# Lookup leaves in one array, and three of a piece's four first-level picks as one instruction

## The chip, the cores and the metric

The kernel runs on all 8 cores of one Trainium2 chip, each core on its own share of the queries. The metric is the device time of one execution in microseconds (us), that of the slowest core. The granted clock is the share of TensorE's full clock that the chip allowed.

## What is computed

Two transformer layers on x of shape 2 x 1024 x 256, in float32. Cut to what matters:

```python
x = x + L0_attn(layernorm(x), ...)        # causal differential attention, 8 heads of 32, two score maps each
x = x + L0_ffn(layernorm(x), ...)         # silu(gate) * up, hidden width 1024
x = x + L1_attn(layernorm(x), memory)     # 3 retrieval steps over 256 memory rows, 8 heads of 128, entmax weights
x = x + L1_ffn(layernorm(x), lut, gate_idx, up_idx, down_idx)

# L1_ffn
def _ghost_linear(x, idx, lut):           # lut has 16 entries, idx holds 0 to 15
    w = lut[idx]
    return einsum('bsh,oh->bso', x, w)
gate, up = _ghost_linear(x, gate_idx, lut), _ghost_linear(x, up_idx, lut)   # 688 x 256 each
return _ghost_linear(silu(gate) * up, down_idx, lut)                        # 256 x 688
```

## The kernel before, in words

A core owns 256 queries of one batch, two tiles (t = 0, 1) of 128. Five kinds of work run interleaved: the context (`Context`, stream p: normalising all 1024 tokens in pairs of tiles, projecting keys, queries and values), the memory keys and values (stream m), the attention of tile t (`Attention`, streams a0 and a1), for each tile a stream x0 or x1 (first feed-forward, the ends of the retrieval, second feed-forward), for each tile a stream r0 or r1 (the retrieval: three steps; in each, scores, a start threshold, three evaluations of a threshold search with ScalarE's relus at L1161, VectorE's statistics at L1180 and short vector steps on VectorE and POOL, then the weights), and the lookup (`LutWeights`, stream l).

The lookup turns 4288 indices per partition into weights, in 8 pieces of 536. For a piece n, VectorE takes the four bits of the index (`dve_bit`, L599, 536 elements each). POOL (`pool_leaf`, L619) and ScalarE (`act_leaf`, L625) write eight leaves from bit 0: leaf k holds entry 2k or 2k + 1 of the table. For piece 0 POOL writes all eight, for each later piece each writes four. Leaf 0 lies in the index array itself, where the weights are to end up; leaves 1 to 7 are buffers that every piece uses anew. VectorE then picks (`dve_pick`, L628 to L640): at level 1 it copies leaf 1 over 0, 3 over 2, 5 over 4 and 7 over 6 where bit 1 is set (COPY_PREDICATED, L639), at level 2 leaf 2 over 0 and 6 over 4 by bit 2, at level 3 leaf 4 over 0 by bit 3. A short BATCH_NORM_STATS2 on a spare tile (L637) stands ahead of each level. A level waits until the one before is done. Bits and leaves of the next piece wait, by the semaphore `pick_done` and the count that `picked(n, k)` gives, until the picks that read their buffer are done. The second feed-forward waits for all picks of all pieces.

What sets the order: each stream has its parts in order for each engine, and `INTERLEAVED` (L1302) is a string for each engine that says from which stream the next part is taken ("p*13 a0 p*2" is thirteen parts of the context, one of attention tile 0, two of the context). Each engine runs its queue strictly in that order, so a part that waits holds up all behind it. The loads are issued by SP in one fixed order (L211) and do not change.

Parts that the prediction speaks of: `rstd i` is POOL's pair L273 and L275; `normalise i` is L288; y_maps is written at L765 by `dve_turn` (attention, one head group); `norm` of x0 and x1 writes norm_x (L861 or L956), which TensorE turns (L868, L962); r0's and r1's threshold steps on POOL are L1216 to L1228 and the step L1234 after them; L887 is the up-projection of a feed-forward.

## Time and profile before

| | us |
|---|---|
| median of 2 runs | 246.41 (245.62 and 247.2) |
| the profiled execution | 245.91 |
| its span, slowest core (core 7) | 244.1 |
| spans of the 8 cores | 242.3 to 244.1 |
| mean granted clock of the 8 cores | 0.901 to 0.916 |

The rows below are of core 7. Times in them count from the first instruction of the span. A row of a timeline with "x3" is three instructions merged, and the time covers all three; records of neighbouring instructions on one engine overlap a little. PE is TensorE (PEld its weight loads), DVE is VectorE, ACT is ScalarE. "[0.76 <-DVE y_maps L765]" says that the engine stood idle for 0.76 us before the row, until VectorE's y_maps was written.

### The profile page before, as it was taken

The numbers are of one execution on the slowest core, as the hardware profiler recorded it, in microseconds if no ns is written. First come the engines' busy times: TensorE is split into PE (matmuls) and PEld (weight loads), VectorE is DVE, ScalarE is ACT, GpSimd is POOL, SyncE is SP. The second block draws the span as 40 slices with busy tenths as digits, with TensorE's granted clock in tenths as the row PEclk, the third lists the DMA queues.
The fourth block names the chain that finished last, engine by engine and source line by source line (L and its number), as shares of the span: only waits on it lengthen the run. The fifth ranks groups of instructions, "written<-read, shape, count | busy, mean of one in ns | idle before, by whom it ended". The sixth has DMA issues, their size and how long they took to land.

```text
span 244.1 us, 4196 instructions; the slowest of 8 cores (242.3 to 244.1 us)
## 1 busy us (share of the span) xinstructions
PE 193.2 (79%) x1436; PEld 162.3 (66%) x1436; DVE 188.9 (77%) x523; ACT 169.2 (69%) x336; POOL 71.2 (29%) x163
## 2 busy tenths in 40 slices
PE   7878989998999899895899303989104999499995
PEld 7666767865778578694879103978103998489783
DVE  1789696899899688897989899998998687760211
ACT  2148675799999756675888789978599798566010
POOL 2717952094484534134131112021112101210100
PEclk9999997999999999999799755899855799679999
DMA  5999993000000000000000000000000000000000
GB/s 114 289 284 359 332 323 130 0 1 3 3 0 3 1 3 0 0 3 0 0 3 3 0 0 0 0 0 4 0 1 1 0 3 0 0 1 3 0 21 21
DMA packets 3477, 11.65 MB, mean 48 GB/s; under 512 B 384, under 2 KB 1024, under 8 KB 2688
## 3 DMA queue, kind: packets, MB, share of 16 engines
q1 hardware_dynamic: 3456, 11.39, 14.9%
q8 instruction: 11, 0.18, 0.3%
q14 instruction: 10, 0.08, 0.1%
HBM read 11.12 MB, written 0.26 MB: 47 GB/s over the span
## 4 chain that ended last, share of the span: by engine, by line
PE 47%; DVE 24%; ACT 15%; POOL 7%; issue 4%; DMA 3%; SPq 1%; POOLq 0%; DVEq 0%; ACTq 0%
PE banks L887 11%; ACT r_over L1161 10%; PE banks L734 6%; DVE r_stats L1180 6%; PE banks L910 5%; PE banks L1101 5%; PE banks L1288 4%; PE banks L1119 4%; PE banks L704 3%; DMA X<-in_x_own 3%; DVE r_top L1128 3%; PE banks L1087 2%; POOL lut_leaf L619 2%; DVE lut_leaf L639 2%; PE banks L494 1%
## 5 line engine op out<-in xcount | busy, mean ns | idle before, releaser
L1161 ACT ACTIVATE r_over<-r_scores,r_nt 128x256 f32<-128x256 f32 x132 | 54.5, 498 | 5.6 <-POOL r_nt L1228 2.1
L619 POOL TENSOR_SCALAR lut_leaf<-lut_bit,lut_delta,constants 128x536 f32<-128x536 int32 x28 | 33.1, 1192 | 32.3 <-DVE lut_leaf L639 31.5
L1288 PE MATMUL banks<-ident,r_over 128*128 128x128 f32 x96 | 16.1, 324 | 24.3 <-ACT r_over L1161 24.2
L1180 DVE BATCH_NORM_STATS2 r_stats<-r_over 128x6 f32<-128x512 f32 x48 | 31.1, 686 | 3.1 <-ACT r_over L1161 2.6
L1288 PEld LDWEIGHTS banks<-ident,r_over 128*128 128x128 f32 x96 | 13.4, 167 | 27.6 <-issue 26.9
L1119 PE MATMUL banks<-r_K,r_xi 128*128 128x256 f32 x96 | 24.0, 390 | 5.6 <-ACT r_scores L1151 5.6
L1101 PE MATMUL banks<-r_scores,r_V 128*128 128x128 f32 x192 | 24.1, 285 | 0.0
L1101 PEld LDWEIGHTS banks<-r_scores,r_V 128*128 128x128 f32 x192 | 23.5, 203 | 0.4 <-ACT r_scores L1294 0.4
L639 DVE COPY_PREDICATED lut_leaf<-lut_bit,lut_leaf 128x536 f32<-128x536 int32 x32 | 23.7, 794 | 0.0
L1151 ACT ACTIVATE r_scores<-banks,r_start 128x256 f32<-128x256 f32 x48 | 19.1, 482 | 6.5 <-DVE r_start L1144 6.5
L1119 PEld LDWEIGHTS banks<-r_K,r_xi 128*128 128x128 f32 x96 | 17.5, 193 | 8.6 <-issue 6.7
L625 ACT ACTIVATE lut_leaf<-lut_bit,constants,lut_delta 128x536 f32<-128x536 int32 x28 | 22.2, 829 | 1.0 <-DVE lut_leaf L639 1.0
L717 ACT ACTIVATE probs<-banks 128x1792 f32<-128x1792 f32 (+2 forms) x12 | 17.4, 1449 | 7.6 <-PE banks L708 6.8
L1216 POOL TENSOR_TENSOR r_s_sq<-r_s 128x8 f32<-128x8 f32 x12 | 2.5, 212 | 67.3 <-DVE r_s L1197 67.3
L599 DVE TENSOR_SCALAR lut_bit<-idx 128x536 int32<-128x536 int32 x32 | 16.3, 514 | 6.4 <-ACT lut_leaf L625 3.3
L1128 DVE MAX8 r_top<-banks 128x8 f32<-128x256 f32 x48 | 18.0, 421 | 2.5 <-PE banks L1119 2.2
L734 PE MATMUL banks<-probs,V 128*64 128x256 f32 (+3 forms) x192 | 19.3, 351 | 0.0
L639 DVE COPY_PREDICATED idx<-lut_bit,lut_leaf 128x536 f32<-128x536 int32 x24 | 18.2, 759 | 0.0
L734 PEld LDWEIGHTS banks<-probs,V 128*64 128x64 f32 x192 | 12.7, 147 | 5.2 <-issue 1.4
L1180 DVE BATCH_NORM_STATS2 r_stats<-r_scores 128x6 f32<-128x512 f32 x24 | 15.7, 691 | 0.4 <-ACT r_scores L1151 0.4
L887 PE MATMUL banks<-ffn_norm_T,idx 128*128 128x128 f32 (+1 forms) x96 | 14.4, 313 | 1.1 <-ACT ffn_norm_T L873 1.1
L887 PEld LDWEIGHTS banks<-ffn_norm_T,idx 128*128 128x128 f32 (+1 forms) x96 | 13.1, 213 | 2.6 <-issue 2.1
(158 smaller groups left out, 380.6 us busy)
## 6 DMA issues: line engine op xcount, KB each, us to landing
idx<-in_idx SPq DMA_DIRECT2D x1, 1340.0 KB, 20.2
x_ctx<-in_x_ctx SPq DMA_DIRECT2D x4, 256.0 KB, 5.7
w_gate<-in_w_gate SPq DMA_DIRECT2D x1, 1024.0 KB, 11.8
w_up<-in_w_up SPq DMA_DIRECT2D x1, 1024.0 KB, 13.9
w_down<-in_w_down SPq DMA_DIRECT2D x1, 1024.0 KB, 16.9
r_wq<-in_Wq SPq DMA_DIRECT2D x1, 1024.0 KB, 21.8
r_wo<-in_Wo SPq DMA_DIRECT2D x1, 1024.0 KB, 24.9
idx<-in_idx SPq DMA_DIRECT2D x1, 536.0 KB, 12.8
```

The source lines that it names most:

```text
L619: pool.tensor_scalar(self.leaf_of(n, k), self.bit[0][:, :], self.delta[:, k:k + 1], pairs[:, k, 0:1], ALU.mult, ALU.add)\
L625: act.activation(self.leaf_of(n, k), self.bit[0][:, :], ACT.Identity, scale=self.delta[:, k:k + 1], bias=pairs[:, k, 0:1])\
L639: dve.copy_predicated(self.leaf_of(n, left), self.bit[k][:, :], self.leaf_of(n, left + (1 << k - 1)))\
L734: last = pe.matmul(sums[:, :, P - w:P], g.V[:, kt, HPG * grp + h, :], self.probs[:, number % 2, h, at:at + 2 * w].rearrange("p (s q) -> p ...
L887: last = pe.matmul(self.ps[0:r, self.banks[n % len(self.banks)], (2 * part + j) * P:(2 * part + j + 1) * P], w[:, kc, f * P:f * P + r], se ...
L1101: last = pe.matmul(self.ps[:, self.bank(*use), j * P:(j + 1) * P], self.g.r_V[:, c, h * RD:(h + 1) * RD], self.wT[:, (4 * quad + j) * MC + ...
L1119: last = pe.matmul(self.ps[:, self.bank("scores", s, pair), j * MEM:(j + 1) * MEM], self.xi[:, h, :], self.g.r_K[:, self.heads[h], :], sta ...
L1128: dve.max(out=self.top[:, 2 * pair + j, :], in_=self.ps[:, self.bank("scores", s, pair), j * MEM:(j + 1) * MEM])\
L1151: act.activation(self.S[:, h, :], self.ps[:, self.bank("scores", s, pair), j * MEM:(j + 1) * MEM], ACT.Relu, bias=self.vec["start"][:, h:h ...
L1161: act.activation(self.over[:, h, :], self.S[:, h, :], ACT.Relu, bias=self.vec["nt"][:, h:h + 1]).then_inc(self.act_relu, 1)
L1180: dve.bn_stats(self.stats[k % 2][:, h:h + 2, :].rearrange("p a b -> p (a b)"), over[:, h:h + 2, :].rearrange("p a b -> p b a")).then_inc(s ...
L1288: last = pe.transpose(self.ps[:, self.bank(*use), (h % 2 * MC + c) * P:(h % 2 * MC + c + 1) * P], self.over[:, h, c * P:(c + 1) * P], self ...
```

## The change

Leaves 1 to 7 become one array of 7 x 536 in place of seven buffers of 536. At level 1, the pick into leaf 0 stays an instruction of its own; the picks into leaves 2, 4 and 6 become one instruction over three strided rows, whose mask is bit 1 repeated three times. A piece then counts 5 picks in place of 7. The order strings of all four engines are written anew; each has as many parts as before.

```diff
@@ LutWeights
-    PICKS = LEAVES - 1
+    PICKS = LEAVES // 2 + 1
...
-        self.leaf = [None] + [mem.take(f"lut_leaf{k}", [P, self.PIECE]) for k in range(1, self.LEAVES)]
+        self.leaf = mem.take("lut_leaf", [P, self.LEAVES - 1, self.PIECE])
...
-        return self.leaf[k][:, :] if k else self.out[:, n * self.PIECE:(n + 1) * self.PIECE]
+        return self.leaf[:, k - 1, :] if k else self.out[:, n * self.PIECE:(n + 1) * self.PIECE]
...
-        return n * self.PICKS + self.LEAVES - (self.LEAVES >> k)
+        return n * self.PICKS + (0, 2, 4, 5)[k]
...
         dve.bn_stats(self.spare[:, :], self.delta[:, :])
+        if k == 1:
+            mask = self.bit[1][:, :].unsqueeze(1).to_broadcast([P, 3, self.PIECE])
+            dve.copy_predicated(self.leaf_of(n, 0), self.bit[1][:, :], self.leaf_of(n, 1)).then_inc(self.pick_done, 1)
+            dve.copy_predicated(self.leaf[:, 1:6:2, :], mask, self.leaf[:, 2:7:2, :]).then_inc(self.pick_done, 1)
+            return
         for left in range(0, self.LEAVES, 1 << k):
```

The order strings, cut to where the streams change place most. Spelled out, the stretches that the prediction speaks of are these ("pick 0 1" is piece 0, level 1; "turn 0 0" is tile 0, head group 0 of the attention):

```
VectorE, from units 1 on
  before: mem_moments, masks, lut_differences, sums 2, bit 0 0, units 2, moments 3, lambda_sums, moments 4, normalise 3,
          mem_normalise, bit 0 1, bit 0 2, bit 0 3, normalise 4, lambda, bit 1 0, pick 0 1, bit 1 1, pick 0 2, bit 1 2,
          turn 0 0, pick 0 3, sums 3, sums 4, bit 1 3, units 3, units 4, turn 0 1, bit 2 0, pick 1 1, attn_out 0, ...
  after:  masks, sums 2, mem_moments, units 2, moments 3, lut_differences, lambda_sums, moments 4, normalise 3, bit 0 0,
          normalise 4, mem_normalise, bit 0 1, bit 0 2, sums 3, bit 0 3, lambda, bit 1 0, pick 0 1, turn 0 0, bit 1 1,
          pick 0 2, bit 1 2, pick 0 3, sums 4, units 3, bit 1 3, turn 0 1, bit 2 0, pick 1 1, units 4, ...
POOL, after fill 1
  before: mem_rstd, leaf 0 1, leaf 0 5, rstd 3, leaf 0 3, rstd 4, leaf 0 7, ... leaf 2 2, ffn_moments 0 0, leaf 2 0
  after:  mem_rstd, rstd 3, rstd 4, leaf 0 1, leaf 0 5, leaf 0 3, leaf 0 7, ... leaf 1 0, ffn_moments 0 0, leaf 2 1
TensorE, tile 1's attention beside tile 0's feed-forward
  before: ... down 0, hidden 3, scores 1 1 0, values 1 0 3, down 1, down 2, down 3, turn 1 0, scores 1 1 1
  after:  ... scores 1 1 0, down 0, values 1 0 3, hidden 3, down 1, turn 1 0, down 2, down 3, scores 1 1 1
VectorE, r0's first step beside tile 1's feed-forward (stats k: evaluation k)
  before: sums 0, bit 7 0, denominator, inverse, down 0, pick 6 1, down 1, down 2, rate, stats 1 (two), down 3,
          stats 1 (two), ffn_out, moments 1, squares 1, bit 7 1, sums 1, norm 1, excess, bend, inverse, step, move,
          pick 6 2, stats 2 (two), bit 7 2, stats 2 (two), squares 2, sums 2, denominator, ...
  after:  sums 0, denominator, inverse, pick 6 1, down 0, rate, stats 1 (two), down 1, stats 1, down 2, stats 1,
          squares 1, down 3, sums 1, excess, bend, inverse, step, ffn_out, move, moments 1, bit 7 1, norm 1,
          pick 6 2, stats 2 (four), squares 2, sums 2, bit 7 2, denominator, ...
ScalarE, the same stretch
  before: gate 1, gate 2, relus 1 (three pairs of heads), gate 3, relus 1 (last pair), leaf 7 3, leaf 7 7, norm 1, relus 2 (four)
  after:  gate 1, relus 1 (three), gate 2, relus 1 (last), gate 3, leaf 7 3, leaf 7 7, relus 2 (two), norm 1, relus 2 (two)
POOL, the same stretch
  before: rate, leaf 7 1, leaf 7 5, moments 1, fall, leaf 7 2
  after:  rate, fall, leaf 7 1, moments 1, leaf 7 5, leaf 7 2
```

Further changes in the strings exchange neighbouring parts of r0, r1 and the attention by one or two places. In TensorE's queue the output projection of tile 0's attention also moves from behind memory 2 to behind the last key turn.

## Rows read from the trace of the kernel before

**Rows 1.** The page of the slowest core: span and busy time

```profile
span 244.1 us, 4196 instructions; the slowest of 8 cores (242.3 to 244.1 us)
...
PE 193.2 (79%) x1436; PEld 162.3 (66%) x1436; DVE 188.9 (77%) x523; ACT 169.2 (69%) x336; POOL 71.2 (29%) x163
```

**Rows 2.** Windows by stage; columns: us, busy us (instructions) of PE, PEld, DVE, ACT, POOL, clock, DMA

```profile
60.00:80.00 20.00, 19.82 (x211) 15.65 (x212) 17.24 (x34) 19.39 (x23) 12.31 (x11) 1.00 0.01 2
...
114.00:160.00 46.00, 28.72 (x172) 25.88 (x173) 42.04 (x131) 36.66 (x86) 9.74 (x33) 0.78 0.00 1
160.00:211.00 51.00, 32.61 (x201) 28.45 (x199) 44.16 (x140) 41.93 (x101) 7.03 (x32) 0.82 0.00 1
211.00:220.00 9.00, 8.68 (x52) 8.10 (x53) 5.41 (x16) 6.40 (x17) 0.80 (x4) 0.72 0.00 1
```

**Rows 3.** Chain that ended last, in order of time (start us, us)

```profile
30.67 0.66 DVE idx L639
31.34 1.97 DVE lut_leaf L639 x3
...
117.22 0.66 DVE idx L639
...
154.82 2.39 ACT r_over L1161 x6
...
211.32 8.32 PE banks L887 x48
...
232.48 6.03 PE banks L887 x48
```

**Rows 4.** Groups of instructions by line and shape (count | busy us, mean ns | idle before)

```profile
L619 POOL TENSOR_SCALAR lut_leaf<-lut_bit,lut_delta,constants 128x536 f32<-128x536 int32 x28 | 33.1, 1192 | 32.3 <-DVE lut_leaf L639 31.5 <-DVE lut_bit L599 0.8
L1180 DVE BATCH_NORM_STATS2 r_stats<-r_over 128x6 f32<-128x512 f32 x48 | 31.1, 686 | 3.1 <-ACT r_over L1161 2.6
...
L639 DVE COPY_PREDICATED lut_leaf<-lut_bit,lut_leaf 128x536 f32<-128x536 int32 x32 | 23.7, 794 | 0.0
...
L265 DVE BATCH_NORM_STATS2 p_stats<-x_ctx 128x6 f32<-128x256 f32 x8 | 3.0, 416 | 5.7 <-DMA x_ctx<-in_x_ctx 5.7
...
L397 DVE TENSOR_TENSOR unit<-banks,rroot 128x512 f32<-128x512 f32 x4 | 2.8, 692 | 0.1
```

**Rows 5.** Timeline of DVE (start us, us, line, operation, tiles, count [idle before])

```profile
23.50 1.20 DVE L288 TENSOR_SCALAR x_ctx<-x_ctx,p_mean_var,p_rstd 128x256 f32<-128x256 f32 x2
...
30.16 0.44 DVE L599 TENSOR_SCALAR lut_bit<-idx 128x536 int32<-128x536 int32 x1 [1.96 <-POOL idx L619]
...
36.65 0.42 DVE L765 TENSOR_TENSOR y_maps<-banks,rden 128x256 f32<-128x256 f32 x1
```

**Rows 6.** Timeline of DVE, the first search steps

```profile
107.10 2.06 DVE L639 COPY_PREDICATED lut_leaf<-lut_bit,lut_leaf 128x536 f32<-128x536 int32 x3
...
118.42 1.30 DVE L1180 BATCH_NORM_STATS2 r_stats<-r_over 128x6 f32<-128x512 f32 x2
```

**Rows 7.** Timeline of POOL, piece 0's leaves

```profile
20.42 1.57 POOL L619 TENSOR_SCALAR lut_leaf<-lut_bit,lut_delta,constants 128x536 f32<-128x536 int32 x2 [0.79 <-DVE lut_bit L599]
```

**Rows 8.** Timeline of PE, attention stage

```profile
37.13 0.50 PE L704 MATMUL banks<-qT,kT 32*128 32x128 f32 x8 [1.55 <-DVE y_maps L765]
```

**Rows 9.** Timeline of PE, later

```profile
81.04 1.15 PE L704 MATMUL banks<-qT,kT 32*128 32x256 f32 x16 [0.76 <-DVE y_maps L765]
...
115.75 0.44 PE L962 MATMUL banks<-ident,norm_x 128*128 128x128 f32 x2 [2.80 <-DVE norm_x L956]
```

**Rows 10.** Timeline of ACT, tile 0's first reading of a threshold

```profile
108.02 2.49 ACT L1161 ACTIVATE r_over<-r_scores,r_nt 128x256 f32<-128x256 f32 x6
```

**Rows 11.** Timeline of POOL: a threshold step with no pick beside it

```profile
106.36 0.20 POOL L1225 TENSOR_TENSOR r_nt<-r_num,r_rq 128x8 f32<-128x8 f32 x1
```

**Rows 12.** Timeline of POOL: threshold steps beside the picks of piece 7

```profile
159.05 0.49 POOL L1225 TENSOR_TENSOR r_move<-r_num,r_rq 128x8 f32<-128x8 f32 x1
159.62 0.56 POOL L1228 TENSOR_TENSOR r_nt<-r_nt,r_move 128x8 f32<-128x8 f32 x1
```

More of the change, by code:

```diff
@@ L1303 @@
     "pe":
-        "p*13 a0 p*2 a0*4 p a0*4 m p a0 m*2 a0 m a0 p*3 m*5 x0 a1 x0 a1*3 x0 a1*3 x0*3 a1*2 x0*3 a1*3 x0 a1 r0 a1*4 r0 a1 r0*2 a1*2 "
-        "r0*2 x1*10 r1*4 r0 r1 r0 r1 r0*8 r1*9 r0*2 r1 r0*8 r1*9 r0*2 r1 r0*4 x0*6 r1*6 x1*2 x0*3 x1*7",
+        "p*13 a0 p*2 a0*4 p a0*4 m p a0 m*3 a0 p m p*2 a0 m*4 x0 a1 x0 a1*4 x0 a1*2 x0 a1 x0 a1 x0*2 a1 x0*2 a1*2 x0 a1*2 r0 a1*3 r0 "
+        "a1 r0*2 a1*2 r0*2 x1*10 r1*4 r0 r1 r0*2 r1 r0*7 r1*9 r0*3 r1 r0*7 r1*9 r0*2 r1 r0*4 x0*6 r1*6 x1*2 x0*3 x1*7",
     "act":
[4 rows of a table removed]
[4 rows of a table added]
     "dve":
[4 rows of a table removed]
[4 rows of a table added]
     "pool":
-        "p*5 m l*2 p l p l*12 x0 l*12 x0 l*5 x1 r0*3 l*2 x1 r0 l r0*2 l r1*4 r0*3 r1*2 r0*3 r1*4 r0*3 r1*2 r0*3 r1*3 x0 r1*3 x1",
+        "p*5 m p*2 l*12 x0 l*15 x0 l*5 x1 r0*4 l x1 l*2 r0*2 l r1*4 r0*3 r1*2 r0*3 r1*4 r0*3 r1*2 r0*3 r1*3 x0 r1*3 x1",
 }
```

16 rows, old and new, of the table INTERLEAVED are left out of this document.

## The prediction, made before the changed kernel ran

> **What bounds the kernel now.** I read the page first, then the windows by stage, then the chain of waits, and last the timelines where the change touches the chain. The span is 244.1 us and the profiled execution took 245.91 us, so 1.81 us lie around the span. TensorE is busy 79% and VectorE 77% of it [rows 1]: no single engine bounds the whole. The windows split it. From 60 to 80 us TensorE is busy 19.82 of 20 us: that stage goes by matmuls, and VectorE's picks are off its path except where a matmul waits for VectorE. From 114 to 160 us and from 160 to 211 us TensorE is busy only 28.72 of 46 and 32.61 of 51 us, while VectorE is busy 42.04 of 46 (91%) and 44.16 of 51 (87%) [rows 2]: there two dependent searches, r0 and r1 (one for each tile of queries), share VectorE and ScalarE. The tail after 211 us is matmuls again. The lookup touches the chain in few places: the picks of piece 0 at 30.67 and 31.34 us and the second level of piece 6 at 117.22 us [rows 3].
>
> **The merged picks.** For a piece, level one was four predicated copies of 536 elements; now it is one of 536 and one of 3 x 536 = 1608. Per piece two instructions go, in all 16 of 56 picks, so VectorE should have 507 instructions instead of 523. The three copies that become one take 1.97 us by the chain [rows 3], 0.657 us each from start to start, though one alone is recorded with 0.794 us on the mean [rows 4]; the records overlap. How much of 0.657 us is elements? BATCH_NORM_STATS2 over 512 elements takes 686 ns and over 256 elements 416 ns [rows 4]: 270 ns for 256 elements, 1.055 ns each. At that rate 536 elements are 565 ns, and 92 ns are fixed. The merged copy then moves the engine on by 1608 x 1.055 + 92 = 1788 ns instead of 1970. Gain: 0.18 us a piece, 1.46 us of VectorE's time over 8 pieces.
>
> No row shows a predicated copy with a repeated mask or with three strided rows. Bounds: if nothing of the 0.657 us were fixed, the gain is 0. If the recorded 0.794 us less 0.565 us were all saved, it is 2 x 0.23 = 0.46 us a piece. Below zero: the nearest row with a repeated operand, L397, does 512 elements in 692 ns against 686 ns for 512 elements without one [rows 4], so a penalty of 6 ns is what the rows bear out; a mask that halves the rate would cost 1.7 us a piece. I take 0.18 us.
>
> Of this, only piece 0 lies on the chain. Piece 6's level one at 107.10 us [rows 6] has matmuls beside it; around piece 7's the chain runs through ScalarE, which still has six relus of 2.39 us in all from 154.82 us [rows 3]. I count piece 0 below and 0.1 us for all others, since VectorE is not quite full anywhere. The picked leaves come no earlier relative to their readers otherwise: the counts of the semaphore change (2, 4 and 5 picks after the levels instead of 4, 6 and 7), but each level is still awaited whole, and the leaves were already at consecutive addresses (536 x 4 = 2144 bytes, a multiple of 32), so the array by itself costs and gains nothing.
>
> **The new order, place 1: start of the attention.** Matmuls for the scores wait 1.55 us until 37.13 us for y_maps [rows 8], which VectorE makes at 36.65 us [rows 5], after two levels of piece 0's picks. In the new order that turn of the first head group stands right behind level one. Against this, POOL now does the two statistics steps (rstd 3 and 4) before any leaf of piece 0, and the first bit of piece 0 moved on VectorE behind normalise 3, so the bit waits for the normalisation that starts at 23.50 us and takes 1.20 us [rows 5], and the leaves begin near 24.9 us instead of 20.42. Two leaves take 1.57 us [rows 7], 0.785 each; eight are 6.3 us; I add 1.3 us for the VectorE steps that block POOL meanwhile. They end near 32.5 us, where VectorE used to get them at 30.16 us [rows 5]. Queued behind them on VectorE: bit (0.35), spacer (0.08), copy (0.66), merged copy (1.79), the reciprocal and y_maps (0.65): 3.5 us. That is 36.0 us instead of 37.07. Gain: 1.0 us. Bounds: if the leaves take POOL's mean of 1.192 us each [rows 4], they end at 34.4 us and the step comes 0.9 us late; if nothing blocks them, 31.2 us, and a gain of the whole idle, 1.55 us. What is late next is the same group's attention, on TensorE, so a gain here is kept.
>
> **Place 2: tile 1's first head group.** TensorE turns it, then waits 0.76 us at 81.04 us for y_maps [rows 9]. In the new order the turn stands ahead of two groups of down-projection matmuls, which cover VectorE's part. Gain 0.76 us; bounds 0 and 0.76. Late next is r0's normalisation, which now has a lookup pick and bit ahead of it; in the new order it follows its statistics directly, so I see no new wait.
>
> **Place 3: the first search steps.** ScalarE starts r0's relus of evaluation one at 108.02 us [rows 10], although their threshold is ready at 106.56 us (106.36 + 0.20) [rows 11]: a gate activation stands before them in its queue. In the new order six relus go first. On VectorE, bits and down-projection products are spread behind r0's statistics. Added up from the durations, the statistics of evaluation two, now at 118.42 us [rows 6], should start near 117.0 us, and r1's input, for which TensorE waits 2.80 us until 115.75 us [rows 9], about where it is. So one search gains 1.4 us and the other nothing, and both share a VectorE that is 91% busy. I take 0.5 us; bounds -0.5 (r1 falls behind) and 1.4. The other swaps in the order exchange neighbours whose waits end at the same time; I price them at 0, within 0.5 us either way.
>
> **Sum.** 1.0 + 0.76 + 0.1 + 0.5 = 2.4 us: 245.91 becomes 243.5 us. The profiled execution is 0.5 us below the median of the runs (246.41), so on that scale the forecast is **244.0 us**. By the bounds: -0.9 + 0 + 0 - 0.5 - 0.5 = 1.9 us slower, and 1.55 + 0.76 + 0.3 + 1.4 + 0.5 = 4.5 us faster: 241.9 to 248.3 us before the rivals.
>
> **Rivals.**
> (A) The gains are given back at the next wait and only the merged copies count. For it: the stages after 114 us are two coupled searches with many equal paths. Against it: places 1 and 2 are idle times of TensorE ahead of a stage that TensorE fills. Time: 246.41 - 0.3 = 246.1 us.
> (B) Slower: piece 0's leaves come too late. Place: VectorE in front of level one of piece 0, with the turn of the first head group queued behind. It decides from 33.5 us on (33.5 + 3.5 = 37.0, today's time). For it: leaves average 1.192 us [rows 4], which ends them at 34.4 us. Against it: alone they take 0.785 us [rows 7]. Price 0.9 us and no gain elsewhere: 247.3 us.
> (C) Faster by TensorE's clock. The granted clock is 0.78 and 0.82 of full speed over the two search stages and 0.72 from 211 to 220 us [rows 2], where 48 matmuls of L887 take 8.32 us; the same 48 take 6.03 us later [rows 3]. The clock falls there after idle gaps, between its two levels of 2.4 and 1.2 GHz. If shorter gaps let it stay up in the tail, 2.3 us go, and some 0.7 us in the matmuls before: 244.0 - 3.0 = 241.0 us. Against it: the long gaps (TensorE waits for whole evaluations of the searches) stay.
> (D) The repeated mask halves the rate: 1.7 us a piece, on the path at piece 0 and felt at pieces 6 and 7: 244.0 + 5 = 249 us, or up to 252. Against it: L397 [rows 4].
> (E) The long copy shuts POOL out. A threshold step of POOL takes 0.20 us with no pick beside it [rows 11] and 0.49 and 0.56 us beside the picks of piece 7 [rows 12]. So POOL's steps seem to wait for the copy that runs, and a merged copy is 1.1 us longer. Three short copies let a waiting step in between; one does not. Only pieces 6 and 7 have searches beside them: at most 2 x 1.1 = 2.2 us, if each hits a step on the path; half of it is 1.1 us, so 245.1 us. For the forecast: the step after piece 6's level one feeds only a reciprocal that VectorE does after the copy anyway.
> The Trainium skill, "SBUF — State Buffer", section "Who interferes with whom", says that a VectorE instruction with two SBUF inputs contends with a GpSimd instruction that reads SBUF, and that whoever issued first keeps the shared ports for the whole instruction. By that rule, the trace agrees in the two steps just shown, and the change lengthens the longest hold; it would give (E)'s time.
>
> **How the numbers follow.** Forecast 0.52, A 0.18, B 0.08, C 0.10, D 0.04, E 0.08. The range is 241.0 to 247.3 us: it holds the forecast with its bounds to four parts in five, A, B, E and the edge of C. Two per cent of 246.41 us are 4.9 us, about what a measurement of this kernel can tell from no change. Faster than 241.5 us: most of C and a little of the forecast's end, 0.11. Slower than 251.3 us: half of D and a little of B, 0.03. Within: 0.86.
>
> **What would show it.** Right: VectorE has 507 instructions; eight predicated copies of 128x1608 of about 1.9 us; level one ends near 35.3 us and TensorE's wait at 37 us is under 0.8 us; the wait at 81 us is gone; the statistics of r0's second evaluation start 3 to 4 us earlier in all. Wrong: merged copies above 2.1 us (D); leaves of piece 0 done after 33.5 us (B); POOL's small steps of over 1 us with idle time behind them (E); gaps at 37 and 81 us gone and the start of the search no earlier than 113 us, or earlier but the tail not (A); L887 in the tail near 6 us for both tiles (C).

## The result, and the profile of the changed kernel

The changed kernel takes 252.22 us (median; the runs compared lie from 250.65 to 252.42 us) where the kernel before takes 246.87 us on the same chip. The ratio is 1.0213, with a 95% interval of 1.0185 to 1.024: 2.1% slower, outside the predicted range. Some runs were disturbed by a lower clock on one half of the chip, and only the others are compared, here and below.

The page of the changed kernel's slowest core (core 1; the profiled execution took 251.68 us), for [rows 1], and part 4 of the page, the chain of work that ended last, by engine:

```profile
span 249.9 us, 4180 instructions; the slowest of 8 cores (247.6 to 249.9 us)
...
PE 194.4 (78%) x1436; PEld 159.8 (64%) x1436; DVE 189.1 (76%) x507; ACT 169.5 (68%) x336; POOL 69.4 (28%) x163
...
DVE 45%; PE 26%; ACT 13%; issue 7%; POOL 5%; DMA 3%; SPq 0%; DVEq 0%; POOLq 0%; ACTq 0%
```

The span is 5.8 us longer, with 16 VectorE instructions fewer, as counted, and with the same busy time on every engine within 2 us. So the time is not in the work but between it. In the kernel before, TensorE held 47% of the chain and VectorE 24%; here it is the other way round. Line numbers behind the merged pick are 5 higher than before (L709 is the scores' matmul, L908 the product that makes ffn_hidden, L915 the down-projection).

The windows by stage, for [rows 2]:

```profile
60.00:80.00 20.00, 16.29 (x170) 12.30 (x167) 16.67 (x28) 15.69 (x17) 12.39 (x11) 0.91 0.01 2
114.00:160.00 46.00, 27.18 (x151) 23.00 (x151) 40.19 (x125) 35.30 (x83) 9.84 (x31) 0.78 0.00 1
160.00:211.00 51.00, 35.50 (x227) 30.91 (x226) 44.83 (x137) 42.40 (x101) 6.81 (x30) 0.83 0.00 1
```

The stage from 60 to 80 us, which TensorE filled to 99%, is the one that broke: 16.29 us busy instead of 19.82, and a granted clock of 0.91 instead of 1.00 (more on this below). To see where the rest went, I follow TensorE's first instruction of each step that every kernel has, and the distances between them. "ffn0 t0" is where TensorE turns norm_x for tile 0's first feed-forward (L873; L868 before), "r0 in" and "r1 in" where it turns a search's input (L967; L962 before), "r0 out" the output of r0's last step (L985; L980 before). The start of the first one differs by up to 3 us from core to core of one kernel, so the distances are the better measure. Before is core 7 and after is core 1, the slowest of each.

| start in us | ffn0 t0 | r0 in | ffn0 t1 | r1 in | r0 out | last ffn, t1 |
|---|---|---|---|---|---|---|
| before | 55.77 | 84.06 | 101.11 | 115.75 | 203.52 | 231.48 |
| after | 53.59 | 86.34 | 104.89 | 120.91 | 209.08 | 237.00 |
| after less before | -2.18 | +2.28 | +3.78 | +5.16 | +5.56 | +5.52 |

The changed kernel is 2.2 us ahead at the end of the front, loses 4.5 us until r0's input, 1.5 us more until tile 1's feed-forward, 1.4 us more until r1's input, and next to nothing (0.4 us) in the 90 us of searches behind that.

**How much of this is TensorE's clock.** Two of these numbers hold 1.6 us each that the order of the queues alone does not make. Over the eight cores of the changed kernel the first distance has two values: 31.20 us on five cores, 32.76 to 32.82 us on cores 0, 1 and 5. Only on these three the granted clock fell, from 2.4 to 1.2 GHz for a part of the stretch from 72 to 77 us. Cores 1 and 6, which had been equally busy just before (columns as in [rows 2]):

```profile
68.00:72.00 4.00, 1.89 (x25) 1.19 (x18) 3.97 (x9) 3.97 (x6) 3.98 (x3) 1.00 0.00 0
72.00:76.00 4.00, 4.00 (x32) 3.45 (x32) 3.02 (x6) 0.80 (x2) 0.79 (x1) 0.64 0.00 0
```

```profile
68.00:72.00 4.00, 1.88 (x25) 1.20 (x18) 3.97 (x9) 3.97 (x6) 3.96 (x3) 1.00 0.00 0
72.00:76.00 4.00, 4.00 (x38) 3.14 (x38) 3.02 (x6) 1.72 (x3) 0.79 (x1) 1.00 0.00 0
```

In the kernel before the first distance is 28.28 to 28.30 us on all eight cores. So the new order costs 2.9 us of it at full clock and 4.5 us with the fall. The lead of 2.2 us holds such a fall as well, on the other side: on core 7 before, the clock is 0.58 from 38 to 42 us, where cores 1 and 2 have 1.00. From VectorE's last statistics on the context (L265) to ffn0 t0 that core needs 32.90 us, its neighbours 31.28 to 31.54, and every core of the changed kernel 30.74 to 30.76. At full clock the lead is 0.5 us.

**The front, as predicted (place 1).** VectorE and TensorE, for [rows 5] and [rows 8]; POOL, for [rows 7]:

```profile
31.82 0.44 DVE L599 TENSOR_SCALAR lut_bit<-idx 128x536 int32<-128x536 int32 x1 [1.43 <-POOL idx L619]
...
32.90 1.98 DVE L641 COPY_PREDICATED lut_leaf<-lut_bit,lut_leaf 128x1608 f32<-128x1608 int32 x1
...
35.32 0.42 DVE L770 TENSOR_TENSOR y_maps<-banks,rden 128x256 f32<-128x256 f32 x1
```

```profile
35.80 0.50 PE L709 MATMUL banks<-qT,kT 32*128 32x128 f32 x8 [0.76 <-DVE y_maps L770]
```

```profile
24.70 6.25 POOL L619 TENSOR_SCALAR lut_leaf<-lut_bit,lut_delta,constants 128x536 f32<-128x536 int32 x7
30.94 0.78 POOL L619 TENSOR_SCALAR idx<-lut_bit,lut_delta,constants 128x536 f32<-128x536 int32 x1
```

The leaves of piece 0 end at 31.72 us (I had 32.5), y_maps starts at 35.32 (I had 36.0), TensorE's wait is 0.76 us instead of 1.55. What becomes of this gain is shown by the run with the new front only.

**Where the lead is lost: POOL, 50 to 60 us.** POOL now takes the two steps of `ffn_moments 0 0` ahead of three leaves of piece 2, and the leaves then end late for VectorE:

```profile
51.08 0.66 POOL L860 TENSOR_TENSOR ffn_rstd<-ffn_mean_var,eps 128x1 f32<-128x1 f32 x1 [8.83 <-DVE ffn_mean_var L856]
51.82 0.79 POOL L862 TENSOR_TENSOR ffn_rstd<-ffn_rstd,power 128x1 f32<-128x1 f32 x1
52.60 2.35 POOL L619 TENSOR_SCALAR lut_leaf<-lut_bit,lut_delta,constants 128x536 f32<-128x536 int32 x3
54.94 0.78 POOL L619 TENSOR_SCALAR idx<-lut_bit,lut_delta,constants 128x536 f32<-128x536 int32 x1
```

```profile
55.81 0.44 DVE L599 TENSOR_SCALAR lut_bit<-idx 128x536 int32<-128x536 int32 x1 [2.28 <-POOL idx L619]
...
56.88 1.96 DVE L641 COPY_PREDICATED lut_leaf<-lut_bit,lut_leaf 128x1608 f32<-128x1608 int32 x1
```

```profile
58.94 1.56 ACT L625 ACTIVATE lut_leaf<-lut_bit,constants,lut_delta 128x536 f32<-128x536 int32 x2 [1.30 <-DVE lut_leaf L641]
60.41 1.85 ACT L722 ACTIVATE probs<-banks 128x2048 f32<-128x2048 f32 x1
```

```profile
62.31 0.71 PE L709 MATMUL banks<-qT,kT 32*128 32x256 f32 x8 [1.60 <-ACT probs L722]
```

The reader is to read this from the bottom up. TensorE waits 1.60 us for an exp of ScalarE; the exp stands behind two leaves of piece 3; these wait for the merged copy of piece 2, which VectorE can't start before POOL has written piece 2's leaf 0. Before the change the level-one pick into leaf 0 of pieces 2, 3 and 4 started at 56.10, 65.04 and 73.88 us; here these start at 56.24, 64.96 and 73.90. That the times agree is chance, since core 7 before had its slow clock in front of them. Counted from ffn0 t0, the pick of piece 2 comes 0.32 us behind on every core before and 2.66 us behind on every core here: TensorE comes some 0.5 us earlier, the lookup some 1.8 us later. Lines of the kernel before and of the changed one:

```profile
56.10 0.74 DVE L639 COPY_PREDICATED idx<-lut_bit,lut_leaf 128x536 f32<-128x536 int32 x1
...
65.04 0.75 DVE L639 COPY_PREDICATED idx<-lut_bit,lut_leaf 128x536 f32<-128x536 int32 x1
```

```profile
56.24 0.75 DVE L640 COPY_PREDICATED idx<-lut_bit,lut_leaf 128x536 f32<-128x536 int32 x1
...
64.96 0.75 DVE L640 COPY_PREDICATED idx<-lut_bit,lut_leaf 128x536 f32<-128x536 int32 x1
```

**VectorE, 60 to 80 us.** Two of tile 0's feed-forward products (L908, `down 0` and `down 1`) stand behind piece 3's levels 2 and 3 instead of ahead of them; before, the first was made at 68.13 us:

```profile
70.78 0.73 DVE L644 COPY_PREDICATED idx<-lut_bit,lut_leaf 128x536 f32<-128x536 int32 x1
71.41 0.73 DVE L908 TENSOR_TENSOR ffn_hidden<-ffn_gate,banks 128x256 f32<-128x256 f32 x2
```

```profile
71.87 1.16 PE L892 MATMUL banks<-ffn_norm_T,w_gate 128*128 128x128 f32 x8 [2.11 <-DVE ffn_hidden L908]
```

```profile
76.61 1.88 ACT L722 ACTIVATE probs<-banks 128x2048 f32<-128x2048 f32 x1 [3.81 <-PE banks L709]
```

The third group of gate and up matmuls needs the PSUM bank that the first product reads. So TensorE waits 2.11 us in the middle of its best stage, and ScalarE then 3.81 us for TensorE; on core 2, which has the same wait of TensorE (2.13 us) at full clock, ScalarE's is 2.28 us.

At full clock TensorE's waits add up to the loss. Behind ffn0 t0 it waits 0.60, 0.18 and 0.76 us up to r0's input before (core 2) and 0.60, 1.60 and 2.13 us here (core 2): 2.8 us more, for a distance that grew by 2.9.

**ScalarE, near 85 us.** Three of its leaves of piece 5 stood ahead of an exp (`exp 1 1 1`) whose scores come late; now they stand behind it, and two of them behind r0's input (`norm 0`, L975) as well, so ScalarE waits with nothing to do and writes them later. The last leaf of the piece has also changed places with the next exp:

```profile
84.60 1.88 ACT L722 ACTIVATE probs<-banks 128x2048 f32<-128x2048 f32 x1 [2.36 <-PE banks L709]
86.38 0.82 ACT L625 ACTIVATE lut_leaf<-lut_bit,constants,lut_delta 128x536 f32<-128x536 int32 x1
87.10 0.80 ACT L975 ACTIVATE r_hid_T<-banks,constants 128x128 f32<-128x128 f32 x2
87.79 1.55 ACT L625 ACTIVATE lut_leaf<-lut_bit,constants,lut_delta 128x536 f32<-128x536 int32 x2
89.24 1.66 ACT L722 ACTIVATE probs<-banks 128x1792 f32<-128x1792 f32 x1
90.78 0.83 ACT L625 ACTIVATE lut_leaf<-lut_bit,constants,lut_delta 128x536 f32<-128x536 int32 x1
```

Before the change the three were written from 79.14 us on and the last at 85.24. VectorE's next bit, at 86.20 us before, comes at 91.75. Counted from r0's input that is 2.1 us behind it before and 5.4 us here:

```profile
91.75 0.44 DVE L599 TENSOR_SCALAR lut_bit<-idx 128x536 int32<-128x536 int32 x1 [5.43 <-ACT lut_leaf L625]
```

All of VectorE's queue behind that bit is late, and the end of tile 1's attention with it.

**The first search steps (place 3).** VectorE, POOL and TensorE, for [rows 6], [rows 11] and [rows 9]:

```profile
110.34 2.00 DVE L641 COPY_PREDICATED lut_leaf<-lut_bit,lut_leaf 128x1608 f32<-128x1608 int32 x1
...
116.05 0.41 DVE L908 TENSOR_TENSOR ffn_hidden<-ffn_gate,banks 128x256 f32<-128x256 f32 x1
...
119.95 0.90 DVE L961 TENSOR_SCALAR norm_x<-X,r_mean_var,r_rv 128x256 f32<-128x256 f32 x1 [0.72 <-POOL r_rv L957]
...
122.12 1.89 DVE L1185 BATCH_NORM_STATS2 r_stats<-r_over 128x6 f32<-128x512 f32 x3
```

```profile
110.57 1.85 POOL L1239 TENSOR_SCALAR r_scaled<-r_nt 128x8 f32<-128x8 f32 x1
```

```profile
120.91 0.69 PE L967 MATMUL banks<-ident,norm_x 128*128 128x128 f32 x2 [3.27 <-DVE norm_x L961]
```

Counted from the turn of tile 1's feed-forward (101.11 before, 104.89 here), r0's statistics of evaluation two start after 17.31 us before and 17.23 us here: a gain of 0.1 us, not 1.4. r1's input comes after 14.64 us before and 16.02 us here: 1.4 us lost. Its fourth product (116.05) now stands behind all statistics of r0's evaluation one, and its normalisation follows from that.

### The profile page after: what moved, and what is told of

It is laid out like the page before. It is cut to its first block, busy times and chain, and to the rows that moved or that the text cites. A ratio compares the mean times of both kernels' runs of the same rounds, so it can differ in the third digit from the quotient of the medians.

```text
span 249.9 us, 4180 instructions; the slowest of 8 cores (247.6 to 249.9 us)
## 1 busy us (share of the span) xinstructions
PE 194.4 (78%) x1436; PEld 159.8 (64%) x1436; DVE 189.1 (76%) x507; ACT 169.5 (68%) x336; POOL 69.4 (28%) x163
## 4 chain that ended last, share of the span: by engine, by line
DVE 45%; PE 26%; ACT 13%; issue 7%; POOL 5%; DMA 3%; SPq 0%; DVEq 0%; POOLq 0%; ACTq 0%
DVE r_stats L1185 12%; ACT r_over L1166 7%; DVE lut_leaf L641 5%; PE banks L892 4%; DVE r_top L1133 3%; PE banks L1106 3%; DMA X<-in_x_own 3%; PE banks L1293 3%; PE banks L1092 3%; PE banks L915 2%; PE banks L709 2%; PE banks L344 2%; DVE idx L644 2%; PE banks L1124 2%; PE banks L739 2%
## 5 line engine op out<-in xcount | busy, mean ns | idle before, releaser
L619 POOL TENSOR_SCALAR lut_leaf<-lut_bit,lut_delta,constants 128x536 f32<-128x536 int32 x28 | 30.7, 1104 | 24.1 <-DVE lut_leaf L641 21.0
L1293 PEld LDWEIGHTS banks<-ident,r_over 128*128 128x128 f32 x96 | 12.9, 163 | 28.3 <-issue 27.7
L1106 PE MATMUL banks<-r_scores,r_V 128*128 128x128 f32 x192 | 23.0, 276 | 0.7 <-ACT r_scores L1299 0.7
L1106 PEld LDWEIGHTS banks<-r_scores,r_V 128*128 128x128 f32 x192 | 22.1, 192 | 1.2 <-ACT r_scores L1299 1.2
L739 PE MATMUL banks<-probs,V 128*64 128x256 f32 (+3 forms) x192 | 17.8, 331 | 0.0
L641 DVE COPY_PREDICATED lut_leaf<-lut_bit,lut_leaf 128x1608 f32<-128x1608 int32 x8 | 15.8, 1976 | 0.0
L709 PE MATMUL banks<-qT,kT 32*128 32x256 f32 (+3 forms) x192 | 13.3, 388 | 3.0 <-ACT probs L722 2.2
L892 PE MATMUL banks<-ffn_norm_T,idx 128*128 128x128 f32 (+1 forms) x96 | 13.9, 304 | 1.7 <-ACT ffn_norm_T L878 1.1
L908 DVE TENSOR_TENSOR ffn_hidden<-ffn_gate,banks 128x256 f32<-128x256 f32 (+2 forms) x16 | 5.8, 377 | 12.4 <-ACT ffn_gate L902 12.4
L1114 ACT ACTIVATE r_xi<-banks 128x512 f32<-128x512 f32 x16 | 9.6, 601 | 8.0 <-PE banks L1106 4.5
```

Source lines behind the costliest of these rows:

```text
L619: pool.tensor_scalar(self.leaf_of(n, k), self.bit[0][:, :], self.delta[:, k:k + 1], pairs[:, k, 0:1], ALU.mult, ALU.add)\
L641: dve.copy_predicated(self.leaf[:, 1:6:2, :], mask, self.leaf[:, 2:7:2, :]).then_inc(self.pick_done, 1)
L739: last = pe.matmul(sums[:, :, P - w:P], g.V[:, kt, HPG * grp + h, :], self.probs[:, number % 2, h, at:at + 2 * w].rearrange("p (s q) -> p ...
L892: last = pe.matmul(self.ps[0:r, self.banks[n % len(self.banks)], (2 * part + j) * P:(2 * part + j + 1) * P], w[:, kc, f * P:f * P + r], se ...
L1106: last = pe.matmul(self.ps[:, self.bank(*use), j * P:(j + 1) * P], self.g.r_V[:, c, h * RD:(h + 1) * RD], self.wT[:, (4 * quad + j) * MC + ...
L1293: last = pe.transpose(self.ps[:, self.bank(*use), (h % 2 * MC + c) * P:(h % 2 * MC + c + 1) * P], self.over[:, h, c * P:(c + 1) * P], self ...
```

## The experiments

Where an order changes, the diff shows the stretch of the queue spelled out, as in the section on the change; minus is what the experiment started from. "After" is the changed kernel, "distances" are those between ffn0 t0, r0 in, ffn0 t1 and r1 in on the slowest core: 28.29, 17.05 and 14.64 us before, 32.75, 18.55 and 16.02 us after. The first of these has its value at full clock beside it where a core's clock fell: 31.20 us after.

**Merged picks alone, order of before** (twice)

```diff
     after.py
-    INTERLEAVED as in the changed kernel
+    INTERLEAVED as in the kernel before
```

> The leaf array and the merged copies with the old order of all four engines. Order theory (the new order costs the time, the merged copies cost nothing): 245.5 to 247 us, at most 1 us under the kernel before, since 1.4 us less of VectorE's work lies mostly beside other work. Copy theory (the merged copy holds VectorE and the ports so long that POOL and the searches run late): 250 to 252 us, near the changed kernel.

> The merged copies with the old order once more, for a ratio. In e1 TensorE's inputs came 0.24 to 0.43 us earlier than before all along the run. If that is the whole worth of the merged copies: ratio 0.997 to 1.000. If the 1.4 us that the prediction took off VectorE's work counted in full: 0.994.

Measured: 245.46 us in the first (a single run), 245.26 us in the second, ratio 0.9975 (0.9954 to 0.9997). Distances 28.26, 17.04, 14.64 and 28.26, 17.05, 14.63: those of before to 0.03 us. The merged pick by itself makes nothing slower; by the ratio it gives 0.1 to 1.1 us. The traces show only 0.1 us of that: 31.23 us instead of 31.30 from the last statistics on the context to ffn0 t0 (medians of the cores), and 0.03 us in the distances. The copy, by its line:

```profile
L641 DVE COPY_PREDICATED lut_leaf<-lut_bit,lut_leaf x8: 1958/1974/1985, 31.8 to 152.7; 128x1608 f32<-128x1608 int32 x8
```

**The new order alone, with the four picks of before**

```diff
     before.py
-    INTERLEAVED as in the kernel before
+    INTERLEAVED as in the changed kernel
```

> The new order with the old buffers and four copies at level one. Order theory: 252 to 253.5 us, as slow as the changed kernel or slower by what the merged copies save (up to 1.4 us). Copy theory: 245 to 247 us.

Measured: 252.15 us in a single run; before, measured beside it, took 246.44 us. The whole loss is in the order. One run gives no interval, but 5.7 us is far outside the spread of before there (245.9 to 246.64).

**Merged picks, and the new order only in the front** (context and memory, up to the attention's output projection)

```diff
     after.py, behind the front (attn_out 0 on PE, bit 2 0 on DVE, leaf 0 2 on POOL)
-    INTERLEAVED as in the changed kernel
+    INTERLEAVED as in the kernel before
```

> Merged copies; of the new order only the stretch of context and memory (all four engines, up to the last of memory's parts, some 53 us into the run), the rest as before. Order theory: the trace of the changed kernel is 2.2 us ahead at the turn of the first feed-forward's input (53.59 against 55.77 us), and the loss comes later, so 244 to 246 us; if the picks of later pieces catch up and take the lead back, 246 us. If the front part itself is what costs: 249 us or more.

Measured: 245.18 us, ratio 0.9949 (0.9921 to 0.9976), distances 28.26, 17.05, 14.64. TensorE's wait for y_maps is the 0.76 us of the changed kernel:

```profile
36.38 0.50 PE L709 MATMUL banks<-qT,kT 32*128 32x128 f32 x8 [0.76 <-DVE y_maps L770]
```

This is the lowest median here, below both kernels. Over the merged picks alone place 1 gives nothing that the traces show: y_maps' reader on TensorE comes 12.97 us behind the last statistics on the context instead of 14.18 (14.25 before the change), but ffn0 t0 comes 31.19 us behind them instead of 31.23. The gain of 1.2 us is given back at TensorE's next wait, for VectorE's norm_x, before and here:

```profile
55.77 0.44 PE L868 MATMUL banks<-ident,norm_x 128*128 128x128 f32 x2 [0.62 <-DVE norm_x L861]
```

```profile
54.61 0.44 PE L873 MATMUL banks<-ident,norm_x 128*128 128x128 f32 x2 [1.54 <-DVE norm_x L866]
```

The times, 0.9949 and 0.9975, are 0.6 us apart with intervals that overlap.

**After, with VectorE's two products where they were**

```diff
-    pick 3 2, bit 4 2, pick 3 3, down 0, down 1, bit 4 3
+    down 0, pick 3 2, bit 4 2, pick 3 3, bit 4 3, down 1
```

> The changed kernel with one stretch of VectorE's order as before: the products of the first two hidden blocks of tile 0's feed-forward (down 0 and down 1) ahead of piece 3's level two and piece 4's last bit, instead of behind piece 3's level three. In the changed kernel TensorE waits 2.11 us at 71.87 us for the first product. If this wait carries to the end: 249.5 to 250.5 us. If the next wait takes it over: 252 us.

Measured: 249.63 us (a single run), distances 30.32, 18.56, 16.00. The wait of 2.11 us is gone, and another of 1.04 us has come, for a later product:

```profile
79.54 1.13 PE L915 MATMUL banks<-w_down,ffn_hidden 128*128 128x256 f32 x4 [1.04 <-DVE ffn_hidden L908]
```

The first distance is 30.24 to 30.32 us on all eight cores, and none has a fall of the clock in it. So the edit gives 0.9 us at full clock, about the 1.1 us of waits that it saves, and 2.4 us against the core whose clock fell; the other two distances stay as they were.

**After, with the whole attention stretch in the old order on TensorE, ScalarE and VectorE, POOL as changed**

```diff
     pe, act and dve, from tile 0's feed-forward to the start of the search
-    as in the changed kernel
+    as in the kernel before
```

> The changed kernel with the stretch from the first feed-forward of tile 0 to the start of the searches in the old order on TensorE, ScalarE and VectorE; POOL and the rest as changed. If the loss of 4.5 us between the first feed-forward's input (53.59 us) and r0's input (86.34 us) and the 1.5 us after it come from these three engines: r0's input near 82.5 us and 246 to 247 us. If POOL's order (statistics of the feed-forward ahead of piece 2's leaves) makes it: above 249 us.

Measured: 249.5 us, ratio 1.0131 (1.0078 to 1.0183), distances 31.26, 17.56, 16.01. The first one has a fall of the clock in it, near 64 us, as on three other cores; the four cores without it have 30.02 to 30.06 us. Only 1.2 of 2.9 us come back although three engines have their old queues there. So the first distance is not made by the order of these three alone; POOL is left; a run below tests it.

**After, with ScalarE's `norm 0` behind piece 5's leaves**

```diff
-    exp 1 1 1, leaf 5 3, norm 0, leaf 5 7, leaf 5 6
+    leaf 5 3, leaf 5 7, leaf 5 6, exp 1 1 1, norm 0
```

> The changed kernel with five parts of ScalarE's order as before: leaves 3, 7 and 6 of piece 5, the scores 1 1 1, then norm 0; the change has scores, leaf 3, norm 0, leaves 7 and 6. In the changed kernel VectorE stands 5.43 us for ScalarE's leaves of piece 5, until 91.75 us. If norm 0 in front of the leaves makes that wait and it carries: r0's step at 104.89 us comes 1.5 us earlier and the time is 250 to 251 us. If VectorE has slack there: 252 us.

Measured: 250.14 us, ratio 1.0155 (1.0107 to 1.0202), distances 32.74 (31.17 to 31.19 on the five cores at full clock), 17.30, 15.99. Just the second distance changes, by 1.25 of the 1.5 us that it had lost. VectorE's bit follows r0's input by 4.1 us instead of 5.4, where it was 2.1 before: the rest is the piece's last leaf, which this run leaves behind its exp, and that costs the distance no more than 0.25 us.

**After, with the first search step in the old order**

```diff
     VectorE, then ScalarE, POOL
-    rate, stats 1 (two), down 1, stats 1, down 2, stats 1, squares 1, down 3, ...
+    down 1, down 2, rate, stats 1 (two), down 3, stats 1 (two), ffn_out, moments 1, ...
-    relus 1 (three), gate 2, relus 1 (last), gate 3
+    gate 2, relus 1 (three), gate 3, relus 1 (last)
-    fall, leaf 7 1, moments 1, leaf 7 5
+    leaf 7 1, leaf 7 5, moments 1, fall
```

> The changed kernel with r0's first step beside tile 1's feed-forward in the old order (ScalarE, VectorE, POOL). This is place 3 of the prediction. If the new order loses there, as the distance from tile 1's first input to r1's input says (16.02 us against 14.64 us before): 250.3 to 251.2 us. If the prediction was right that it gains for r0: 252.5 to 254 us.

Measured: 250.56 and 250.63 us, distances 32.76 (31.19 to 31.22 on the five cores at full clock), 18.36, 14.64. The third distance is that of before to the hundredth, and TensorE's wait for r1's input too:

```profile
119.69 0.44 PE L967 MATMUL banks<-ident,norm_x 128*128 128x128 f32 x2 [2.80 <-DVE norm_x L961]
```

**After, with POOL's leaves ahead of `ffn_moments 0 0`**

```diff
-    ffn_moments 0 0, leaf 2 1, leaf 2 5, leaf 2 2
+    leaf 2 1, leaf 2 5, leaf 2 2, ffn_moments 0 0
```

> The changed kernel with POOL's statistics step of the first feed-forward behind three leaves of piece 2, as before. In the changed kernel these leaves wait for it until 52.60 us, VectorE waits 2.28 us for them at 55.81 us and ScalarE 1.30 us at 58.94 us. If this delay carries: 250 to 251.5 us. If the wait for the second feed-forward block (71.87 us) absorbs it: 252 us.

Measured: 249.69 us, ratio 1.0139 (1.0071 to 1.0208), distances 29.11, 18.54, 16.00. TensorE's waits in the first distance:

```profile
55.85 0.44 PE L873 MATMUL banks<-ident,norm_x 128*128 128x128 f32 x2 [1.52 <-DVE norm_x L866]
...
63.16 0.71 PE L709 MATMUL banks<-qT,kT 32*128 32x256 f32 x8 [0.18 <-ACT probs L722]
...
72.06 1.16 PE L892 MATMUL banks<-ffn_norm_T,w_gate 128*128 128x128 f32 x8 [1.45 <-DVE ffn_hidden L908]
```

The wait of 1.60 us for the exp is back at 0.18, and that for ffn_hidden is 1.45 us instead of 2.11: 2.1 us less. The first distance is 29.07 to 29.11 us on seven cores (on the eighth the clock fell near 56 us), so the edit gives 2.1 us at full clock, and 3.6 us against the core whose clock fell. In return ffn0 t0 comes 0.4 us later (31.19 us behind the last statistics on the context instead of 30.75), and piece 2's pick is back at 0.32 us behind it. The swap on POOL bought TensorE 0.4 us and made the lookup late, which cost more.

**All four undone together**

```diff
     after.py with the four edits above: down 0 and 1, norm 0, the first search step, ffn_moments 0 0
```

> The changed kernel with four stretches of its order as before at once: down 0 and down 1 on VectorE, norm 0 on ScalarE, the feed-forward's statistics on POOL, and r0's first step beside tile 1's feed-forward. If these four are the whole loss and add up: the distances between TensorE's inputs as in the kernel before (about 28.3, 17.2 and 14.6 us) and 244.7 to 246.5 us. If something else in the new order costs as well: 247.5 us or more.

Measured: 246.12 us, ratio 1.0004 (0.998 to 1.0029), distances 28.51, 17.10, 14.64. Four short swaps make all but 0.3 us of the difference up to r1's input. Undone one at a time, two of them take 0.9 and 2.1 us off the first distance at full clock, together 2.7 of the 2.9 us: their prices nearly add. The 2.4 and 3.6 us read on the slowest cores do not, because both hold the same 1.6 us of the clock. Near 73 us the clock fell on some cores of every kernel with TensorE's two waits of 1.6 and 2.1 us (three of eight cores after the change, as many in the run with the old search step), and on none of the 32 cores of the four kernels that have only one of the two, or neither: the two edits taken alone, all four together, and the last run below. This suggests that the two waits together bring the fall, but does not show it: the clock also fell near 64 us, behind the first of them alone, on four cores of the run with the whole stretch in the old order.

It is still about 1 us slower than the version with the new front only (245.18 us), measured at another time. From r1's input to r0's output its cores have 88.17 to 88.40 us, that one's 87.19 to 88.01 (medians 88.22 and 87.64): some 0.6 us there and 0.3 us ahead of it. The exchanges in the searches that remain were not tried one by one.

**The new front and place 2 alone**

```diff
     TensorE
-    down 2, down 3, turn 1 0
+    turn 1 0, down 2, down 3
     VectorE
-    ffn_out 0, turn 1 0
+    turn 1 0, ffn_out 0
```

> The kernel of e3 (new order in front only) with place 2 of the prediction alone: TensorE turns tile 1's first head group ahead of the down-projections of blocks 2 and 3, and VectorE makes y_maps ahead of ffn_out. If the prediction's 0.76 us is real: the wait of 0.76 us goes and r0's input comes 0.7 us earlier than in e3 (82.87 us), 244 to 244.8 us. If r0's input is delayed by what now stands before ffn_out: no gain, 245.2 us or more.

Measured: 246.41 us, ratio 1.0022 (0.9996 to 1.0047), distances 29.23, 17.05, 14.64: 0.97 us more than without it, where TensorE's wait of 0.76 us for y_maps should have been saved. It is saved, and moves up:

```profile
80.26 0.63 PE L758 MATMUL banks<-ident,y_heads 128*128 128x128 f32 x4 [1.29 <-ACT y_heads L750]
...
85.86 0.44 PE L967 MATMUL banks<-ident,norm_x 128*128 128x128 f32 x2 [0.29 <-DVE norm_x L961]
```

```profile
77.75 1.88 ACT L722 ACTIVATE probs<-banks 128x2048 f32<-128x2048 f32 x1
79.53 0.59 ACT L750 ACTIVATE y_heads<-banks 128x512 f32<-128x512 f32 x1
```

The turn reads y_heads, which ScalarE writes at 79.53 us behind an exp. In the old order two groups of down-projections stood between and covered it. I had looked at what waits behind the turn (VectorE's y_maps) and not at what the turn itself needs. The 0.97 us hold for these neighbours only: the version with four swaps undone still has place 2, no wait for y_heads, and a first distance of 28.51 us, 0.26 us above the 28.25 of the new front alone.

**The new front, and VectorE's two products late**

```diff
-    down 0, pick 3 2, bit 4 2, pick 3 3, bit 4 3, down 1
+    pick 3 2, bit 4 2, pick 3 3, down 0, down 1, bit 4 3
```

> The kernel of e3 with one stretch of the changed order: down 0 and down 1 on VectorE behind piece 3's level two and three. It puts the suspected wait alone into a kernel that does not have it. If that wait costs by itself: TensorE waits about 2 us for the product of block 0, r0's input comes 2.0 to 2.5 us later than in e3, and 247 to 248 us. If it only costs together with the other new parts: 245.5 us.

Measured: 247.01 us, ratio 1.0027 (1.0005 to 1.0048), distances 29.74, 17.05, 14.64: 1.49 us more than without the swap, on all eight cores and at full clock. The mechanism shows itself, a wait of TensorE for ffn_hidden in an otherwise full stage:

```profile
72.50 1.16 PE L892 MATMUL banks<-ffn_norm_T,w_gate 128*128 128x128 f32 x8 [1.42 <-DVE ffn_hidden L908]
```

The size does not carry over. The wait is 1.42 us here and 2.11 us in the changed kernel, where TensorE is ahead of the lookup by another 2.3 us; but undoing the swap there gave back 0.9 us of the first distance, less than the 1.5 us that it costs here, as another wait of 1.04 us took its place.

## Why the prediction was wrong

**The step that failed** is "The other swaps in the order exchange neighbours whose waits end at the same time; I price them at 0, within 0.5 us either way". Three of the four swaps that cost the time were in that sentence: POOL's `ffn_moments 0 0`, VectorE's two products and ScalarE's `norm 0` with the leaves around it. Undone singly they give back 2.1, 0.9 and 1.25 us of a distance at full clock. I had listed POOL's swap and not worked it out, and had not spelled out the other two at all. The fourth, the first search step, is place 3, priced at a gain of 0.5 us; it cost 1.4. On top, the sum had no term for TensorE's clock in a stage that ran at 1.00 before: where it fell behind the new waits, on the slowest core among others, it cost another 1.6 us.

**Under it lies a reading.** From TensorE's 19.82 busy of 20 us I took that the stage from 60 to 80 us "goes by matmuls". The same window showed ScalarE at 19.39 of 20 us [rows 2]. The lookup runs through that stage as a loop of its own, picks of piece n on VectorE, leaves of piece n + 1 on POOL and ScalarE, picks of piece n + 1; its level one comes every 8.7 to 8.9 us in both kernels, 0.32 us behind ffn0 t0 in one and 2.66 us in the other. Its parts stand in the same queues as the attention's exps and the feed-forward's products. I read this as two loops of the same pace that the old order had just fitted into each other; no run varies the pace, so this picture is argued. What undoing the swaps shows is that the places of these few parts held TensorE full: with all four back, it waits 1.45 us between ffn0 t0 and r0's input, where it waited 4.3 us, and 1.5 us before the change. A stage with a full engine is one in which every neighbour is in time, and the swaps are to be priced by how little each neighbour is early.

The Trainium skill, "Perfetto Trace Analysis", section "Optimization Strategies", advises to work on the engines that TensorE waits for when it is idle. The rows at 37 and 81 us agree that it waited for VectorE there; but with the new front only, the 0.8 us saved at 37 us came back as a longer wait for VectorE (0.62 us became 1.54), and with the turn moved alone, the idle of 0.76 us at 81 us went to ScalarE's door, as 1.29 us.

**The merged picks.** 507 instructions and eight copies of 1608 elements, as said. The term was mis-sized: I had the engine moving on by 1.788 us, measured are 1.86 to 1.89 us in the chain, so a piece gives 0.10 us and not 0.18, all eight 0.8 us of VectorE and not 1.46. Three copies of 0.657 us had less fixed cost than the fit through the two statistics' sizes gave. I had given them 0.1 us for all pieces but the first, and 0.3 us under (A); the traces show 0.1 us. The ratio of 0.9975 says 0.6 us, with 0.1 to 1.1 us in its interval, and no row shows the rest.

**Place 1** was right as far as TensorE's wait: leaves, y_maps and wait lie within 0.8 us of what I had. It was wrong in "so a gain here is kept". With the new front only, y_maps' reader comes 1.2 us earlier and ffn0 t0 does not: TensorE waits for norm_x instead, which VectorE makes no earlier.

**Place 2** was wrong: with the neighbours of before, no gain and 0.97 us of loss. The price looked at the wait behind the instruction moved, and missed the input that comes late ahead of it.

**Place 3** was wrong: 0.5 us gained in the forecast, 1.4 us lost by r1 and 0.1 us gained by r0. The lower bound that I had set, -0.5 for "r1 falls behind", was the right mechanism and three times too small. ScalarE's six relus did come first, 5.6 instead of 6.9 us after the landmark, but the threshold's readers on VectorE stand behind `ffn_out`, `moments 1`, `norm 1` and a pick, so nothing of it arrives at the next evaluation.

**The rivals.** (A), gains given back at the next wait and only the merged copies left, is what the new front alone shows of place 1. As a forecast of the time it failed, since losses came that it did not have. (B) is refuted: the leaves of piece 0 end at 31.72 us, before its point of 33.5. (C) is refuted: the mean granted clock is 0.911 on the slowest core, inside the 0.901 to 0.916 of before; over both search stages it is 0.78 and 0.83, where it was 0.78 and 0.82. The means hide that the clock did act, to the other side: 1.6 us in the stage from 60 to 80 us on three cores. (D) is refuted: the merged copies take 1.96 to 2.00 us, under its 2.1. (E)'s hold is there and costs nothing: POOL's step at 110.57 us takes 1.85 us beside the merged copy of 110.34 to 112.34, but its reader on VectorE, at 112.55 us, stands behind that copy anyway. None of the five was a mechanism of the order in the attention stage, and the only one on the slower side that could reach 251 us was about the mask. With 0.03 for slower I had no place for what came.

**What stays open:** the 1 us between the version with four swaps undone and the one with the new front only; what decides on which cores the clock falls, since cores with the same waits differ; and where the rest of the 0.6 us of the merged picks lies.

## What to carry to other kernels

A swap of two neighbours in an in-order queue is free only if both inputs of both are early; write down for each moved part what it waits for as well as who waits for it, with the slack in us, before pricing it at nothing. Follow a gain to the next wait of the same engine as well: 1.2 us gained at one wait was gone at the next. A stage with an engine at 99% was the most fragile here and not the safest: moving two products behind three short parts cost 0.9 to 1.5 us there. Compare the cores of one kernel before pricing an edit by its slowest one: here a fall of the clock on some cores put the same 1.6 us into two prices. And when a change mixes a cheaper instruction with a rewritten order, time them apart first; here the instruction gave at most 1.1 us and the order took 5.7.

## What the runs showed of the hardware

A predicated copy over three strided rows with a repeated mask runs at the rate of a plain one: 1608 elements move the engine on by 1.86 to 1.89 us, against 0.657 us for 536, which by the difference is 1.13 ns an element and about 0.05 us fixed.

POOL's step L1239 on 8 elements a partition took 0.25 us in five of its six records, and 1.85 us in the one beside a merged copy; it ended with the copy (112.42 and 112.34 us). In the kernel before, the same step beside the picks of piece 6 took 0.63 us. The Trainium skill, "SBUF — State Buffer", section "Who interferes with whom", says that a VectorE instruction with two SBUF inputs contends with a GpSimd instruction that reads SBUF, and that the shared port pair is an exclusive lock. This trace agrees, in the one step that met a merged copy.

TensorE's granted clock can differ between cores that do the same work with the same waits: with 1.89 and 1.88 of 4 us busy from 68 to 72 us, core 1 had 0.64 of the full clock in the next 4 us and core 6 had 1.00. The fall cost core 1 1.6 us.
